# Node rows read back in two parts, and row loads issued by SyncE from a register address

**Profiler page.** One profiled execution on the slowest core, in us unless ns is written; L12 is line 12 of the kernel. 1 busy time (PEld: TensorE's weight loads), 2 busy tenths in 40 slices (PEclk: granted clock), 3 DMA queues, 4 the chain that ended last, 5 costly groups with the idle time before them and its releaser, 6 DMA issues. The chain is left out here.

```text
span 1050.5 us, 20759 instructions
## 1 busy us (share of the span) xinstructions
PE 956.8 (91%) x7666; PEld 693.2 (66%) x7666; DVE 624.0 (59%) x1647; ACT 438.0 (42%) x798; POOL 244.1 (23%) x286
## 2 busy tenths in 40 slices
PE   4788999999998999999999999999989998799960
PEld 1667988989897888884444445554567665577740
DVE  8876887878873444653111104456686878466646
ACT  5575787877764001101000001232233654355535
POOL 2200000000000010110000001155455477666620
PEclk9899999999998999999999999899998999999995
DMA  8553555566445687784444634465544133222229
GB/s 272 201 200 146 198 218 218 198 233 239 198 176 192 200 290 246 239 311 172 156 147 142 245 130 143 161 211 182 175 144 154 53 99 103 82 83 84 84 75 334
DMA packets 96188, 187.37 MB, mean 178 GB/s; under 512 B 7118, under 2 KB 71118, under 8 KB 95830
## 3 DMA queue, kind: packets, MB, share of 16 engines
q1 hardware_dynamic: 74294, 126.42, 34.2%
q0 software_dynamic: 18272, 56.14, 16.0%
q10 hardware_dynamic: 3520, 3.42, 1.0%
HBM read 109.07 MB, written 76.88 MB: 177 GB/s over the span
## 5 line engine op out<-in xcount | busy, mean ns | idle before, releaser
L1089 PE MATMUL ps<-region 128*128 128x257 f16 x1250 | 165.2, 273 | 0.0
L1117 PE MATMUL ps<-ef,blocks 125*128 125x257 f16 x1250 | 142.1, 276 | 3.9 <-issue 3.9
L1136 PE MATMUL ps<-blocks,ef 125*128 125x512 f16 (+2 forms) x700 | 142.4, 365 | 1.6 <-DVE ef L1589 1.6
L1117 PEld LDWEIGHTS ps<-ef,blocks 125*128 125x128 f16 x1250 | 123.2, 99 | 22.8 <-issue 4.2
L1052 PE MATMUL ps<-region 128*128 128x512 f16 x625 | 135.9, 379 | 1.1 <-DVE ef L1589 1.1
L1089 PEld LDWEIGHTS ps<-region 128*128 128x128 f16 x1250 | 115.1, 98 | 12.1
L745 ACT ACTIVATE region<-ps 128x500 f16<-128x500 f32 (+1 forms) x175 | 95.6, 547 | 62.8 <-PE ps L1019 59.0
L1136 PEld LDWEIGHTS ps<-blocks,ef 125*128 125x128 f16 x700 | 69.3, 100 | 69.1 <-issue 3.5
L1052 PEld LDWEIGHTS ps<-region 128*128 128x128 f16 x625 | 60.9, 97 | 75.8 <-issue 1.6
L1408 DVE TENSOR_TENSOR blocks<-edge_cols,iota_h 128x1024 f16<-128x1024 f16 (+1 forms) x175 | 110.2, 630 | 0.0
L1019 PE MATMUL ps<-blocks 128*128 128x125 f16 x1250 | 101.0, 220 | 8.5 <-DVE blocks L1408 6.2
(11 more groups left out here) (294 smaller groups left out, 1272.9 us busy)
## 6 DMA issues: line engine op xcount, KB each, us to landing
ounts_src_side_then_rows<-region SPq DMA_DIRECT2D x25, 800.0 KB, 4.7
counts_dst_side<-region SPq DMA_DIRECT2D x25, 800.0 KB, 3.4
region<-ounts_src_side_then_rows SPq DMA_DIRECT2D x25, 800.0 KB, 4.3
blocks<-counts_dst_side SPq DMA_DIRECT2D x10, 1664.0 KB, 10.2
stage<-L_ffn_W POOLq DMA_DIRECT2D x32, 512.0 KB, 5.4
blocks<-counts_dst_side SPq DMA_DIRECT2D x10, 1536.0 KB, 6.5
weights_split<-region POOLq DMA_DIRECT2D x16, 512.0 KB, 5.8
region<-weights_split POOLq DMA_DIRECT2D x16, 512.0 KB, 5.7
```

The costliest lines, as they stand in the source:

```text
L1089: ins = e.matmul(ps[:, 4 + s % 2, 0:n], counts[:, a, :], feat[:, a, at:at + n], start=a == 0 and at == 0, stop=a == NT - 1 and at == LOW, ...
L1117: ins = e.matmul(ps[:, node_bank(b0 + k), 0:n], block_slot(h)[0:SROWS, s - s0, k * P:(k + 1) * P], ef[0:SROWS, s, at:at + n], start=s == 0 ...
L1136: ins = e.matmul(ps[:, 2 * (n % 2) + fb, 0:w], ef[0:SROWS, s, part * LOW + fb * P:part * LOW + (fb + 1) * P], block_slot(h)[0:SROWS, s - s ...
```

**Old kernel.**

| what | value |
|---|---|
| time, median of 3 runs | 1051.49 us (1051.47 to 1051.91) |
| profiled execution: its own time, its span | 1052.65 us, 1050.5 us |
| busy share of the span: PE, DVE, ACT, POOL | 91%, 59%, 42%, 23% |
| GpSimd DMA_INDIRECT, L682 (gather), L667 (scatter), L709 (send) | about 1 us each, next one 0.30 us later when nothing else is waited for |
| SyncE load of the first part of the expert bias rows (1536 KB), issue to landing | 7.3 us |
| SyncE load of the second part (512 KB), issue to landing | 4.6 us |
| distance of one expert tile's first product to the next at the end of the stage (L1264 at 1001.88 and 1005.15) | 3.27 us |
| VectorE L1456, multiply by a weight and add, 128x256 | about 0.44 us each |

**Task.**

```python
# x: 3125 x 256, float32; src, dst: 103125 edges, as node numbers
x = x + gnn(layernorm(x), edges)          # two hypergraph convolutions with W 256 x 256
xf = layernorm(x)
probs = softmax(xf @ gate_w + gate_b)     # 8 experts
top2_vals, top2_idx = top_k(probs, 2)
cw = zeros.at[node, top2_idx].add(top2_vals)
for w1, b1, w2, b2, we in experts:        # w1 256 x 512, w2 512 x 256
    h = gelu(xf @ w1 + b1)
    acc = acc + we[:, None] * (h @ w2 + b2)
x = x + acc
```

**Modification.** Gathers move from GpSimd's indirect DMA to SyncE: it reads the tile's first row number into a register and loads 128 consecutive rows from there. The second pass is ordered in sixteen runs, not eight: first, for each expert, what is left of the first 16 node tiles' rows (up to expert tile 38), then the rest. So once the scatters of expert tiles 0 to 38 have landed, the first 16 node tiles' results are complete: SyncE reads them back in eight pairs through four buffers, VectorE adds them (four operations a pair) between its other work of expert tiles 44 to 57 of the loop, and SyncE stores the pairs. After the last scatter only node tiles 16 to 24 are read back as before. The number of expert tiles stays 56. The computation of the sixteen runs' bounds on VectorE (`vector_dispatch_rest`) works on rows twice as wide and is not shown.

```diff
-    OUTS = [(0, 2), (NT - 1, NT), (2, 6), (6, 12), (12, 18), (18, 22), (22, NT - 1)]
+    A_TILES = (TOP * FIRST * P + NE * (P - 1)) // P - FTILES
+    AHEAD_OUTS = [(a, a + 2) for a in range(0, FIRST, 2)]
+    OUTS = [(FIRST, FIRST + 2), (NT - 1, NT), (FIRST + 2, FIRST + 6), (FIRST + 6, NT - 1)]
     EVEN = TAIL // 16 * 16
...
-        SECOND_AT = 19
         TWICE = 2
-        assert SECOND_AT + AHEAD >= FTILES and SECOND_AT <= FTILES - 4
+        BACK_FROM = FTILES + A_TILES + 5
+        IN_LOOP = (ETILES + 2 - BACK_FROM) // 2
...
             e.wait_ge(s_p2, 4 * NB - 1)
             e.dma_start(b1rows[:, 0:early * H], b1_along[0:early * H].partition_broadcast(P)).then_inc(s_b1_rows, 16)
+            e.wait_ge(s_row_ids, 1)
+            for b in range(8):
+                e.wait_ge(s_sent[b], 16 * TOP * len(range(b, FIRST, 8)))
+            for t in range(4):
+                sync_gather(e, t)
             e.wait_ge(s_p2, 4 * NB)
             e.dma_start(b1rows[:, early * H:], b1_along[early * H:].partition_broadcast(P)).then_inc(s_b1_rows, 16)
+            for t in range(4, FTILES):
+                sync_gather(e, t)
+            e.wait_ge(s_row_ids, 2)
+            for b in range(8):
+                e.wait_ge(s_sent[b], 16 * TOP * len(range(b, NT, 8)))
+            for t in range(FTILES, FTILES + A_TILES + GOT + 2):
+                sync_gather(e, t)
+            for b in range(4):
+                e.wait_ge(s_scattered[b], 16 * len(range(b, FTILES + A_TILES, 4)))
+            for k in range(4):
+                first_nodes_back(e, k)
+            for t in range(FTILES + A_TILES + GOT + 2, ETILES):
+                sync_gather(e, t)
+            for k in range(IN_LOOP):
+                first_nodes_out(e, k)
+                if k + 4 < len(AHEAD_OUTS):
+                    first_nodes_back(e, k + 4)
...
+            for k in range(IN_LOOP, len(AHEAD_OUTS)):
+                first_nodes_out(e, k)
             for k, (a0, a1) in enumerate(OUTS):
-                e.wait_ge(s_done, k + 1)
+                e.wait_ge(s_done, len(AHEAD_OUTS) + k + 1)
...
+        def first_nodes_back(e, k):
+
+            a0, a1 = AHEAD_OUTS[k]
+            if k < 4:
+                e.wait_ge(s_rows_turned, FTILES + 1)
+                e.wait_ge(s_bounds, 1)
+            for c in range(TOP):
+                e.dma_start(back_slots[k % 4][:, c, :, :], picked_dram[c * NPAD + a0 * P:c * NPAD + a1 * P, :].rearrange("(a q) f -> q a f", q=P)).then_inc(s_back[k % 4], 16)
+
+        def first_nodes_out(e, k):
+            a0, a1 = AHEAD_OUTS[k]
+            e.wait_ge(s_done, k + 1)
+            e.dma_start(out[a0 * P:a1 * P, :].rearrange("(a q) f -> q a f", q=P), xt[:, a0:a1, :]).then_inc(s_out, 16)
...
+        def sync_gather(e, t):
+
+            row = e.value_load(row_u[0:1, t:t + 1], min_val=0, max_val=NE * CAP - P)
+            if t >= GOT:
+                e.wait_ge(s_rows_turned, t - GOT + 1)
+                e.wait_ge(s_row_to, t - GOT + 1)
+            e.dma_start(xg_words[:, t % GOT, :], sent_dram[bass.ds(row, P), :]).then_inc(s_rows[t % GOT], 16)
...
-            e.wait_ge(s_row_ids, 1)
-            e.wait_ge(s_p2, 4 * NB - 2)
-            for b in range(8):
-                e.wait_ge(s_sent[b], 16 * TOP * len(range(b, FIRST, 8)))
-            for t in range(AHEAD):
-                pool_gather(e, t)
             for t in range(ETILES):
-                if t < FTILES:
-                    if t + AHEAD < FTILES:
-                        pool_gather(e, t + AHEAD)
-                elif t + AHEAD < ETILES:
-                    pool_gather(e, t + AHEAD)
                 e.wait_ge(s_result_out, t + 1)
                 e.indirect_dma_start(out=picked_dram, out_offset=bass.IndirectOffsetOnAxis(ap=to_row[:, t % 8:t % 8 + 1], axis=0),
                                      in_=yo[:, t % 4, :], in_offset=None).then_inc(s_scattered[t % 4], 16)
                 if t in SENDS_AT:
                     pool_send(e, *SENDS_AT[t])
-                if t == SECOND_AT:
-                    e.wait_ge(s_row_ids, 2)
-                    for b in range(8):
-                        e.wait_ge(s_sent[b], 16 * TOP * len(range(b, NT, 8)))
-                    for k in range(AHEAD):
-                        pool_gather(e, FTILES + k)
-
-        def pool_gather(e, t):
-            if t >= GOT:
-                e.wait_ge(s_rows_turned, t - GOT + 1)
-                e.wait_ge(s_row_to, t - GOT + 1)
-            e.indirect_dma_start(out=xg_words[:, t % GOT, :], out_offset=None, in_=sent_dram,
-                                 in_offset=bass.IndirectOffsetOnAxis(ap=row_u[:, t:t + 1], axis=0)).then_inc(s_rows[t % GOT], 16)
...
-            vector_experts(e, vector_tail(e, v, settle))
-            e.wait_ge(s_x_added, TILES[NB - 2][0])
+            back_ahead = vector_first_nodes(e, v, settle)
+            vector_experts(e, vector_tail(e, v, settle), back_ahead)
+            for _ in back_ahead:
+                pass
...
+        def vector_first_nodes(e, v, settle):
+
+            e.wait_ge(s_x_added, TILES[NB - 2][0])
+            for k, (a0, a1) in enumerate(AHEAD_OUTS):
+                e.wait_ge(s_back[k % 4], 16 * TOP * (k // 4 + 1))
+                for a in range(a0, a1):
+                    for c in range(TOP):
+                        if c:
+                            settle()
+                        ins = e.scalar_tensor_tensor(out=xt[:, a, :], in0=back_slots[k % 4][:, c, a - a0, :], scalar=wgt[:, a, c:c + 1], in1=xt[:, a, :],
+                                                     op0=ALU.mult, op1=ALU.add)
+                        if c and a + 1 == a1:
+                            ins.then_inc(s_done, 1)
+                        else:
+                            ins.then_inc(vstep, v.one())
+                        yield
+
+        def vector_experts(e, tail, back_ahead):
             offset = {}
 
             def target(t):
@@ -1983,12 +2056,16 @@
                     e.wait_ge(s_bounds, 1)
                 if t + 1 < ETILES:
                     target(t + 1)
+                if t >= BACK_FROM:
+                    next(back_ahead)
                 if 1 <= t <= ETILES:
                     rest(t - 1)
-                if t < FTILES - 1 and t % TWICE:
+                if t < FTILES - 1 and (t % TWICE or t == FTILES - 5):
                     next(tail, None)
                 if t >= 2:
                     result(t - 2)
+                if t >= BACK_FROM:
+                    next(back_ahead)
                 if t == FTILES - 2:
                     assert next(tail, None) is None and next(tail, 1) == 1
 
```

More of the change, by code:

```diff
@@ L149, in gnn_moe_kernel @@
         stage = sb("stage", [P, 2, 2 * H], F32)
-        first_f = sb("first_f", [P, NE + 1], F32)
         ybuf = sb("ybuf", [P, 4, D], F32)
@@ L230, in gnn_moe_kernel @@
         blk_h = blk_f.bitcast(F16)
-        GOT, AHEAD = 8, 6
+        GOT = 8
         SLOT = 13 * 512 // 2
@@ L241, in gnn_moe_kernel @@
         tile_cmp = blk_f[:, HCOL + 2 * H:HCOL + 2 * H + 2 * PASS_TILES * NE].rearrange("p (q t k) -> p q t k", q=2, k=NE)
+        bins_over = blk_f[:, HCOL + 2 * H:HCOL + 2 * H + 2 * PASS_TILES * NE].rearrange("p (t k) -> p t k", k=2 * NE)
         assert HCOL + 2 * H + 2 * PASS_TILES * NE <= 2 * SLOT
@@ L251, in gnn_moe_kernel @@
         off_w, off_e = [blk_f[:, REST + k * ETILES:REST + (k + 1) * ETILES].bitcast(I32) for k in (7, 8)]
+        BINS = REST + 9 * ETILES + 16
+        bins_held = blk_f[:, BINS:BINS + 2 * PASS_TILES * NE].rearrange("p (t k) -> p t k", k=2 * NE)
+        bin_first, bin_end, bin_size, bin_step, bin_ends = [
+            blk_f[:, BINS + 2 * PASS_TILES * NE + 18 * k:BINS + 2 * PASS_TILES * NE + 18 * k + 2 * NE + (k == 0)] for k in range(5)]
+        first_f = bin_first
+        assert BINS + 2 * PASS_TILES * NE + 90 <= 3 * SLOT
+        back_slots = [stT[:, 0, :, :].rearrange("p b n -> p (b n)").rearrange("p (c a n) -> p c a n", c=TOP, n=D),
+                      stT[:, 1, :, :].rearrange("p b n -> p (b n)").rearrange("p (c a n) -> p c a n", c=TOP, n=D),
+                      work[:, :, :].rearrange("p (c a) n -> p c a n", c=TOP), ybuf[:, :, :].rearrange("p (c a) n -> p c a n", c=TOP)]
         split = region[:, SPARE:SPARE + 2 * 4 * H].rearrange("p (k n) -> p k n", k=2)
@@ L335, in gnn_moe_kernel @@
         s_scaled = sig("results_weighted")
+        s_back = [sig(f"first_nodes_results_{b}") for b in range(4)]
         s_done, s_out = sig("rows_added"), sig("out_stored")
@@ L578, in sync_program @@
                         e.dma_start(out[a0 * P + r0:a0 * P + r1, :], xt[r0:r1, a0, :]).then_inc(s_out, 16)
-            e.wait_ge(s_out, 16 * (len(OUTS) + 1))
+            e.wait_ge(s_out, 16 * (len(AHEAD_OUTS) + len(OUTS) + 1))
+        def first_nodes_back(e, k):
[9 more added lines that the diff above has]
+            e.dma_start(out[a0 * P:a1 * P, :].rearrange("(a q) f -> q a f", q=P), xt[:, a0:a1, :]).then_inc(s_out, 16)
         def back_landed(e, k):
@@ L1837, in vector_dispatch @@
```

(63 more changed lines are left out.)

**Estimate beforehand.** The prediction took TensorE to bound the expert stage, except at its two ends and in one stretch where GpSimd's queue is full. Sum: 1051.5 - 14.5 - 8.5 + 3 + 1 = 1032.5 us, range 1025 to 1041.

**After the run.** Change in run time: -1.8%.

The changed kernel takes 1032.54 us (median of 4 runs, 1031.29 to 1034.11) against 1051.48 us for the kernel before on the same chip. The ratio is 0.982, 95% interval 0.9805 to 0.9835. The profiled execution took 1034.11 us with a span of 1032.3 us; the span before was 1050.5 us, so 18.2 us less.

The account below looks back on a forecast made before the run.

Parts of the forecast that it names:

- The tail: From first read back to span end: with 9 of 25 node tiles left, about 14.5 us saved.
- GpSimd's freed queue: TensorE's idle time, 850 to 910 us: 8.5 of 10 us back, as GpSimd loses 56 gathers and last sends, scatters come earlier.
- The first loads behind the bias load: Expert stage's start: first gathers stand behind the 7.3 us bias load, delaying the first turn of rows; costs about 3 us.
- VectorE's two more operations a tile at the end: Last expert tiles: two more 0.44 us operations fit in a 3.27 us tile, but may delay TensorE 1 us in all.
- The way to a slower kernel: SyncE's register read, wait and load take over 4 us a tile, adding some 41 us: about 1070 us; slower 0.03.
- the two costs: Added times in the sum: 3 us for first gathers behind the bias load, 1 us for VectorE's operations in the last tiles.

**Why the prediction of 1032.5 us met the time, and which of its terms did not.**

The main cause of the shorter time is that 16 of the 25 node tiles are read back, weighted, added and stored while TensorE still works on expert tiles. After the last scatter only nine are left. From the last scatter's start to the end of the span the kernel took 33.96 us before and 19.68 us after, 14.3 us less. With this part of the change alone, and the gathers left on GpSimd, the kernel took 1035.4 us against 1050.6 us. With SyncE's row loads alone it took 1045.5 us, and the tail stayed at 33.66 us. With only eight node tiles read ahead the kernel took 1039.7 us, and the tail lay between the two at 26.03 us.

- **The tail, forecast 14.5 us less: measured 14.3.** The step held, though its own parts make 13.5 and not 14.5: last landing at 1029, additions done at 1034 and 3 us for the store end at 1037, against 1050.5 us. From the first read's issue the parts were forecast as 10, 5 and 3 us and measured as 8.1, 6.0 and 2.7 us. Five profiles with this same tail, the kernel after among them, have it between 19.68 and 20.30 us.
- **GpSimd's freed queue, forecast 8.5 us back: this is the step that failed.** The prediction took nearly all of TensorE's 10 us of idle time between 850 and 910 us as GpSimd's doing, and expected the last sends and scatters to come earlier. From the first scatter to the last the whole change brought 4.4 us, and SyncE's loads alone brought 5.4 (196.25 to 190.87). Before, TensorE waited 5.8 us there for gathered rows, but also 2.3 us for VectorE's result operation and 1.3 us for what the profile calls issue. Those are not waits for gathered rows. With SyncE's loads alone the waits for rows fell to 0.8 us, but those for VectorE rose to 3.3 and those for issue to 2.2 us. In the whole change, with VectorE's wider computation in it, the rows cost nothing and VectorE 5.1 us. So VectorE was the next limit. With 1.34 us of VectorE work added, the longest wait for it grew from 2.02 to 3.47 us, while spreading GpSimd's sends left it at 2.01 us. The last sends came only 2.5 us earlier: the last of them ended at 895.7 us where it had ended at 898.2. They stand behind scatters at fixed places in the loop, and GpSimd, rid of the gathers, waited 22.2 us there for VectorE's results before it could scatter.
- **VectorE's wider computation of the sixteen runs' bounds was left out of the sum.** Its six operations over all tiles take about 0.67 us each in place of 0.41, and three of them run between the result operation at 885.7 us and the next one, which TensorE waits 2.0 us for. Here are one such operation of the kernel before and the same of the kernel after, from the timelines of VectorE:

```profile
884.87 0.41 DVE L1904 TENSOR_TENSOR blocks<-blocks,tiles_f 128x248 f32<-128x248 f32 x1
```

```profile
887.31 0.67 DVE L1955 TENSOR_TENSOR blocks<-blocks 128x496 f32<-128x496 f32 x1
```

  The kernel with SyncE's loads and the narrow computation is 1.0 us faster from the first scatter to the last (190.87 against 191.86), so this cost about 1.0 us, by one trace of each. TensorE's idle time from 850 to 910 us is no longer for it (6.1 us with the wide computation, 6.6 with the narrow one). What differs is the clock: behind the 2.0 us wait, twelve products took 2.72 us and the next six 1.93 us, where they take 1.59 and 1.47 us at the full clock.
- **The first loads behind the bias load, forecast +3 us: measured +1.3.** The mechanism held. With the four loads issued ahead of the bias load the first scatter came at its old distance of 18.30 us, not 19.58. Mis-sized was how much of it reaches the first result. TensorE turned its first rows 2.0 us later against the bias load's issue (808.31 - 801.18 against 807.09 - 801.99). Before, though, VectorE's first bias operation waited 3.57 us for the bias rows to land, and in the trace after it doesn't, so part of the delay fell into that wait: the operation came 0.6 us later against the bias load's issue. Which of the two comes last differs between traces. In the kernel with eight node tiles ahead, which has the same start, that operation waited for the bias rows again, 4.27 us, and the first scatter came at 19.41 us. The median time did not show the gain: with the loads ahead it was 1032.96 us against 1032.54.
- **VectorE's two more operations a tile at the end, forecast +1 us: measured 0.** TensorE was busy 30.00 of 30 us from 970 to 1000 us and a tile still took 3.27 us. Each operation took 0.48 us, and VectorE had 0.38 us of idle time left ahead of its bias operation:

```profile
985.68 0.48 DVE L2003 SCALAR_TENSOR_TENSOR xt<-work,wgt,xt 128x256 f32<-128x256 f32 x1
986.54 0.75 DVE L2029 SCALAR_TENSOR_TENSOR ef<-ps,iW,ef 128x512 f32<-128x512 f32 x1 [0.38 <-PE ps L1298]
```

- **The way to a slower kernel, over 4 us a tile on SyncE, did not come up.** Four loads were issued in 3.65 us, 0.91 us each, with the register reads, and tiles stayed 3.27 us apart.

By terms, the forecast was 4.1 us too high on the freed queue, 1.7 and 1.0 us too high on the two costs. Another 0.8 us came from the part of the span ahead of the change, which has the same work in both kernels and varied by 1.7 us between eight profiles. That the errors nearly cancel is luck: 18.2 us less by the profiled spans and 18.9 by the medians, against 19.0 forecast. The point estimate met the time closer than its terms did.

Two rules bear on this. The Trainium skill, page "Perfetto Trace Analysis", section "DMA Optimizations", says that spreading DMAs over the engines that can issue them may help where descriptor generation is the bottleneck. The trace agrees within a bound: GpSimd's busy time from 880 to 910 us fell from 22.06 to 17.26 us, the 5.8 us of waits for rows went, and waits for VectorE took 2.8 us of that back. The Trainium skill, page "DMA: Bandwidth & Descriptors", section "Queues, rings and completion order", says that on each DMA engine a queue's descriptors are consumed in ring order. The start agrees: the four row loads behind a 1536 KB load came late enough for a wait of 1.87 us, and ahead of it there was none.

**What to carry to other kernels.**

Work at the end of a kernel that no matmul covers can be moved under the matmuls, as long as the engines that take it on have room in a tile's period. Here 16 of 25 node tiles moved took 14.7 us off the 31.5 us from the first read back to the end. Order the work so that part of the output is final early, and count the tail per unit left. When one queue is freed, look at what ended each wait and not at the idle time as a sum, for the waits with another cause stay, and the next engine takes some of the rest. Look also at the clock behind a long wait, which can add to what the wait costs: 1.3 us here behind one of 4.40 us, in its next twelve products alone. A load that starts a stage is better issued ahead of a large one that is needed later; here the other order cost the first result 1.3 us.

**What the runs showed that had not been expected.**

A two-microsecond wait of TensorE is sometimes followed by a lower granted clock and sometimes not. Windows of 890 to 895 us, first of the kernel after, then of the one with the sends spread; both have the same wait of 2.0 us for VectorE just ahead of the result products:

```profile
890.00:895.00 5.00, 2.98 (x16) 1.98 (x15) 4.83 (x17) 1.70 (x3) 4.08 (x4) 0.74 0.21 62
```

```profile
890.00:895.00 5.00, 3.29 (x24) 2.15 (x25) 4.69 (x17) 0.93 (x2) 2.82 (x3) 1.00 0.19 69
```

In the first, twelve products took 2.72 us, in the second 1.59 us: part of the work ran at the lower of the two levels (1.2 and 2.4 GHz) and then at the higher again. With SyncE's loads alone, where the longest wait there was 1.3 us, the clock stayed at 1.00. The 1.0 us that the wider computation cost goes with the clock's fall and with no more idle time, but no run here has the wait with the clock left at full, all else equal, so how much is VectorE's time itself stays open.

The clock had its share in the kernel before too. Behind its 4.40 us wait for gathered rows the twelve result products took 2.76 us. With the gathers left on GpSimd and only the read back moved, TensorE came to the same rows later, waited 1.29 us, and they took 1.47 us. So a long wait cost more than its length: from the first scatter to the last that kernel took 194.80 us, 1.45 us less than before.

SyncE's loads also landed sooner than GpSimd's gathers. Over the whole stage the median from issue to landing was 2.2 us (first row below, kernel after) against 2.8 us (second row, kernel before). Only at the start, beside the bias loads, was it longer: the nine loads of 798 to 812 us took 3.7 us (third row), and GpSimd's seven gathers there had taken 6.2 us.

```profile
blocks<-ounts_src_side_then_rows SPq DMA_DIRECT2D x56, 132.0 KB, 2.2
```

```profile
blocks<-ounts_src_side_then_rows,row_u POOLq DMA_INDIRECT x56, 2.8
```

```profile
blocks<-ounts_src_side_then_rows SPq DMA_DIRECT2D x9, 132.0 KB, 3.7
```
